# Decoder layer on one core: the feed-forward's last two row tiles transposed by TensorE instead of by DMA

## The diff under test

For tiles 14 and 15 the DMA transposes are gone. GpSimd writes tile 14's integers in two halves, with the power for tile 15 between them; TensorE transposes each half (8 blocks) into a PSUM bank, and ACT copies it to SBUF. Tile 15's scaling is done by VectorE in four quarters in place of ACT's one pass; ACT (quarters 0, 2) and GpSimd (1, 3) take off the constant; TensorE transposes each quarter into a bank of its own, and VectorE (0, 2) and ACT (1, 3) copy it out. Tile 14's down product uses the old bank, tile 15's uses bank 0, and it no longer waits for tile 14's `final`. GpSimd's integers of tile 14 move behind the last turn.

```diff
+    turned_a, turned_b = m.ps[:, 4, :].bitcast(BF16), m.ps[:, 6, :].bitcast(BF16)
+    turned_14 = [turned_a, turned_b]
+    turned_15 = [m.ps[:, b, :].bitcast(BF16)[:, 0:C] for b in (5, 3, 2, 1)]
+    last_bank = m.ps[:, 0, :]
+    HF = FF // 2
     def sync(sp):
...
-        for t in range(NT - 3, NT):
-            turn_act(t, t % 2)
-            store(t - 1, (t - 1) % 2, 1)
-        store(NT - 1, 1, 1)
+        turn_act(NT - 3, 1)
+        for t in range(NT - 4, NT):
+            store(t, t % 2, 1)
...
     def tensor(pe):
...
-        for t in (NT - 2, NT - 1):
-            down(t, t % 2, NT // 2)
+        for h in range(2):
+            pe.wait_ge(s_half.sem, h + 1)
+            for k in range(FK // 2):
+                mm = pe.transpose(turned_14[h][:, k * P:(k + 1) * P], act8[0][:, h * HF + k * P:h * HF + (k + 1) * P],
+                                  identb[:])
+            mm.then_inc(s_turned14.sem, 1)
+
+        def last_turned(n):
+            pe.wait_ge(s_int_act.sem if n % 2 == 0 else s_int_pool.sem, n // 2 + 1)
+            for k in range(CK):
+                mm = pe.transpose(turned_15[n][:, k * P:(k + 1) * P], act8[1][:, n * C + k * P:n * C + (k + 1) * P],
+                                  identb[:])
+            mm.then_inc(s_turned15.sem, 1)
+
+        def last_down(bank, acts, n, done, count):
+            pe.wait_ge(done.sem, count)
+            for k in range(n * CK, (n + 1) * CK):
+                mm = pe.matmul(bank, acts[:, k, :], down_w[:, k, :], start=(k == 0), stop=(k == FK - 1))
+            return mm
+
+        wait(pe, s_fin, NT - 3, 1)
+        for n in range(3):
+            last_down(DB, act8t[0], n, s_out14, n // 2 + 1)
+        last_turned(0)
+        last_turned(1)
+        last_down(DB, act8t[0], 3, s_out14, 2).then_inc(s_dn.sem, 1)
+        last_turned(2)
+        last_turned(3)
+        for n in range(IC):
+            mm = last_down(last_bank, act8t[1], n, s_even15 if n % 2 == 0 else s_odd15, n // 2 + 1)
+        mm.then_inc(s_dn.sem, 1)
     def scalar(act):
...
         square(NT - 1, 3)
-        quantise(NT - 1, 1)
+        for h in range(2):
+            act.wait_ge(s_turned14.sem, h + 1)
+            act.copy(act8t[0][:, h * FK // 2:(h + 1) * FK // 2, :].rearrange("p k t -> p (k t)"), turned_14[h]
+                     ).then_inc(s_out14.sem, 1)
+        for n in (0, 2):
+            act.wait_ge(s_scaled15.sem, n + 1)
+            act.activation(act8[1][:, n * C:(n + 1) * C], act32[:, n * C:(n + 1) * C], ACT.Identity,
+                           bias=m.magic[:, 1:2]).then_inc(s_int_act.sem, 1)
+        for n in (1, 3):
+            act.wait_ge(s_turned15.sem, n + 1)
+            act.copy(act8t[1][:, n * CK:(n + 1) * CK, :].rearrange("p k t -> p (k t)"), turned_15[n]
+                     ).then_inc(s_odd15.sem, 1)
     def vector(dve):
...
         scale(NT - 1, 1)
         final(NT - 3, 1, NT // 2 - 2)
         scale_b(NT - 1, 1)
-        for t in (NT - 2, NT - 1):
-            final(t, t % 2, NT // 2 - 1)
+        dve.wait_ge(s_half.sem, 2)
+        dve.wait_ge(s_qs.sem, NT)
+        for n in range(IC):
+            nc.vector.tensor_scalar(act32[:, n * C:(n + 1) * C], act_w[1][:, n * C:(n + 1) * C], qs[:], MAGIC,
+                                    ALU.mult, ALU.add).then_inc(s_scaled15.sem, 1)
+        for n in (0, 2):
+            dve.wait_ge(s_turned15.sem, n + 1)
+            nc.vector.tensor_copy(act8t[1][:, n * CK:(n + 1) * CK, :].rearrange("p k t -> p (k t)"), turned_15[n]
+                                  ).then_inc(s_even15.sem, 1)
+        final(NT - 2, 0, NT // 2 - 1)
+        final(NT - 1, 1, NT // 2 - 1, last_bank)
     def gpsimd(pool):
...
             weigh(t, 3, r)
-            if after:
+            if after and more:
                 integers(t - 1, 1 - r, after=last and final_first)
...
+        wait(pool, s_a32, NT - 2, 1)
+        wait(pool, s_dn, NT - 4, 1)
+        integers_of(0, 0, HF, s_half)
         power(r4, var, s_var, s_r4, NT - 1)
-        integers(NT - 1, 1)
+        integers_of(0, HF, FF, s_half)
+        for n in (1, 3):
+            pool.wait_ge(s_scaled15.sem, n + 1)
+            integers_of(1, n * C, (n + 1) * C, s_int_pool)
```

More of the change, by code:

```diff
@@ L1037, in ffn @@
     d_place = sig("d_place", 16)
+    s_half, s_turned14, s_out14, s_scaled15, s_int_act, s_int_pool, s_turned15, s_even15, s_odd15 = (
+        sig(n) for n in ("half14", "turned14", "out14", "scaled15", "int_act", "int_pool", "turned15", "even15",
+                         "odd15"))
     d_o = [sig("d_o0"), sig("d_o1")]
@@ L1327, in scale_b, with final @@
                                     ).then_inc(s_fd.sem, 1)
-        def final(t, r, stores):
+        def final(t, r, stores, bank=DB):
             wait(dve, s_dn, t, 1)
@@ L1333, in final @@
                 dve.wait_ge(d_o[r].sem, stores * 16)
-            nc.vector.scalar_tensor_tensor(ot[r][:], DB, fd[r][:], row(t), ALU.mult, ALU.add).then_inc(s_fin.sem, 1)
+            nc.vector.scalar_tensor_tensor(ot[r][:], bank, fd[r][:], row(t), ALU.mult, ALU.add).then_inc(s_fin.sem, 1)
         def turn(t, r, after=True, last=True, rows=True, more=True, pair=0, stores=0, final_first=True):
@@ L1450, in gpsimd, with integers_of @@
         schedule(turn, pool.Fori)
+        def integers_of(r, a, b, done):
+            nc.gpsimd.tensor_scalar(act8[r][:, a:b], act32[:, a:b], 1.0, -MAGIC, ALU.mult, ALU.add
+                                    ).then_inc(done.sem, 1)
+        wait(pool, s_a32, NT - 2, 1)
+        wait(pool, s_dn, NT - 4, 1)
+        integers_of(0, 0, HF, s_half)
         power(r4, var, s_var, s_r4, NT - 1)
-        integers(NT - 1, 1)
+        integers_of(0, HF, FF, s_half)
+        for n in (1, 3):
+            pool.wait_ge(s_scaled15.sem, n + 1)
+            integers_of(1, n * C, (n + 1) * C, s_int_pool)
     return sync, tensor, scalar, vector, gpsimd
```

## The program it belongs to

```python
def bit_linear(x, w):
    xq = activation_quant(x)      # rows scaled to integers in -128..127, and back
    wq = weight_quant(w)          # ternary weights
    return jnp.einsum('bsh,oh->bso', xq, wq)

def _L0_ffn_ref(x, w_gate, w_up, w_down, subln_weight):   # x: 8 x 256 rows of 512
    gate = bit_linear(x, w_gate)                           # 512 -> 2048
    up = bit_linear(x, w_up)
    activated = up * jnp.square(jax.nn.relu(gate))
    activated = subln(activated, subln_weight)             # rms norm over 2048, weighted
    return bit_linear(activated, w_down)                   # 2048 -> 512

x = x + _L0_attn_ref(_layernorm(x), ...)
x = x + _L0_xattn_ref(ctx_2048, ctx_2048, _layernorm(x), ...)
x = x + _L0_ffn_ref(_layernorm(x), ...)
```

## The kernel as it stood

| what | value |
|---|---|
| median of 3 runs | 653.18 us (651.61 to 656.78) |
| the profiled execution's own time | 651.45 us |
| its span in the profile | 649.7 us |
| TensorE busy | 584.2 us, 90% |
| VectorE, ACT, GpSimd busy | 484.3, 457.4, 363.0 us |
| transpose of the activation, issue to landing, median of 16 | 4.4 us |

### Its profile

One profiled execution on the slowest core, in us unless ns is written; L12 is line 12 of the kernel. 1 busy time (PEld: TensorE's weight loads), 2 busy tenths in 40 slices (PEclk: granted clock), 3 DMA queues, 4 the chain that ended last, 5 costly groups with the idle time before them and its releaser, 6 DMA issues.

```text
span 649.7 us, 10218 instructions
## 1 busy us (share of the span) xinstructions
PE 584.2 (90%) x2590; PEld 325.8 (50%) x2590; DVE 484.3 (75%) x936; ACT 457.4 (70%) x783; POOL 363.0 (56%) x327
## 2 busy tenths in 40 slices
PE   5699999999999987979999999965799999999975
PEld 3354453635454542467777777742344434444432
DVE  2737778778878765447877877888889989989860
ACT  1164677676666774178898898864788888888960
POOL 1043626254453625457777777743577777777761
PEclk9889999999999995999999999997899999999997
DMA  8774255546474642055665665532153543533424
GB/s 295 229 226 116 67 118 175 129 161 167 152 212 118 190 106 80 25 159 156 183 181 165 178 185 160 168 88 76 31 106 97 98 99 97 121 97 83 98 66 101
DMA packets 87976, 87.08 MB, mean 134 GB/s; under 512 B 46288, under 2 KB 62160, under 8 KB 87824
## 3 DMA queue, kind: packets, MB, share of 16 engines
q1 hardware_dynamic: 87952, 86.81, 49.2%
HBM read 51.71 MB, written 4.28 MB: 86 GB/s over the span
## 4 chain that ended last, share of the span: by engine, by line
PE 28%; POOL 8%; DVE 8%; issue 6%; DMA 4%; ACT 1%; DVEq 0%; POOLq 0%; SPq 0%; ACTq 0%
PE ps L784 20%; PE ps L1154 5%; POOL big L1411 3%; PE ps L1169 3%; DMA act8t<-ys 3%; POOL ys L1419 2%; DVE toep L1296 2%; DVE st L1248 1%; DVE qo L837 1%; DVE ot L1334 1%; POOL r L1407 1%; DVE x_all L1243 1%; DMA toep<-krows 1%; POOL xq L1426 1%; ACT kv L1193 0%
## 5 line engine op out<-in xcount | busy, mean ns | idle before, releaser
L784 PE MATMUL ps<-kv,toep 128*128 128x288 f32 x640 | 155.8, 406 | 2.0 <-PEq L1482 1.1
L784 PEld LDWEIGHTS ps<-kv,toep 128*128 128x128 f32 x640 | 121.4, 190 | 36.5 <-issue 3.2
L1169 PE MATMUL ps<-wt,xqt 128*128 128x512 bf16 x512 | 120.5, 386 | 13.1 <-DVE toep L1296 6.7
L716 POOL TENSOR_TENSOR pts<-big 128x512 f32<-128x512 f32 x64 | 84.9, 1336 | 58.5 <-ACT big L434 58.2
L434 ACT ACTIVATE big<-ps,kscale 128x512 f32<-128x512 f32 x128 | 85.7, 687 | 43.2 <-PE ps L273 41.2
L1411 POOL TENSOR_TENSOR big<-toep,wst 128x512 f32<-128x512 f32 x64 | 82.7, 1294 | 51.5 <-DVE toep L1296 50.9
L1169 PEld LDWEIGHTS ps<-wt,xqt 128*128 128x128 bf16 x512 | 49.4, 99 | 75.9 <-DVE toep L1296 13.0
L273 PE MATMUL ps<-qx,kx 128*128 128x512 f32 x128 | 76.9, 626 | 9.7 <-DMA qx<-kv 7.9
L837 DVE TENSOR_REDUCE qo<-big 128x2048 f32 (+1 forms) x32 | 72.3, 2259 | 0.0
L593 DVE RECIPROCAL yt<-ps 128x256 f32<-128x256 f32 (+1 forms) x24 | 54.8, 2285 | 20.4 <-PE ps L293 20.4
L1154 PE MATMUL ps<-wt,act8t 128*128 128x512 bf16 x256 | 59.8, 388 | 10.9 <-DMA act8t<-ys 10.0
(11 more groups left out here) (127 smaller groups left out, 964.0 us busy)
## 6 DMA issues: line engine op xcount, KB each, us to landing
qx<-kv SPq DMA_DIRECT2D x128, 128.0 KB, 2.4
wst<-in_wall SPq DMA_DIRECT2D x12, 1024.0 KB, 7.1
wst<-in_wall SPq DMA_DIRECT2D x48, 256.0 KB, 3.6
toep<-krows SPq DMA_DIRECT2D x32, 256.0 KB, 3.6
ctx<-in_ctxt SPq DMA_DIRECT2D x32, 192.0 KB, 2.5
qo<-in_xt SPq DMA_DIRECT2D x8, 512.0 KB, 3.9
out_y<-ot SPq DMA_DIRECT2D x16, 256.0 KB, 2.2
conv_part<-qo SPq DMA_DIRECT2D x14, 256.0 KB, 2.8
```

What stands on the lines that cost most here:

```text
L716: nc.gpsimd.tensor_tensor(pts[:, n % 6, :], pt[:, 0, kv, gp * C:(gp + 1) * C], pt[:, 1, kv, gp * C:(gp + 1) * C], ALU.add).then_inc(s_ps.s ...
L784: mm = pe.matmul(m.ps[:, LB * r + lb, :].rearrange("p (b s) -> p b s", s=WIDE)[:, :, 0:PAIRS], m.toep[r][:, d * P:(d + 1) * P], m.kv[r][:, ...
L1169: mm = pe.matmul(bank[:, n % 2, :], xqt[r][:, k, :], wt[:, k, n * C:(n + 1) * C], start=(k == 0), stop=(k == CK - 1))
```

## On the chip

New time over old: 0.9934, so faster.

The kernel with the change took 648.73 us, the median of 14 runs (645.48 to 652.48), beside 652.42 us before (649.87 to 656.78, 14 runs). The medians differ by 3.7 us. The ratio of the two sets of runs is 0.9934, with a 95% interval of 0.9913 to 0.9956, which is 4.3 us less (2.9 to 5.7 us). In the profile the gain has to be read from the tail alone. The profiled execution has a span of 647.7 us beside 649.7 us, but it comes to the tail about 2.3 us later, since it ran slower in parts that the change doesn't touch. TensorE's first transposes of the feed-forward start at 441.39 us before and at 442.36 us after, and VectorE's pass over `fd` for tile 12 at 604.37 and 606.64 us, so the whole lag is there before the last turns.

What follows compares the result with a forecast made beforehand. A chain of waits in the last 20 us sets the end; 7.3 us of products plus 1.7 us of transposes end it 4.4 us earlier, about 2 us less if the clock is low; mean gain 3.4 us, so 649.7 us (646.8 to 652.6).

Steps and rivals of the forecast that it cites:

- two terms: On TensorE in the tail: 32 down products at the fast pace, 7.3 us, and 16 transposes in between, about 1.7 us.
- the price of the clock: At the first half of the tail's down products: a low clock takes back about 2 us of the 4.4 us.
- the end of tile 14's integers: On GpSimd in the tail: the second half of tile 14's integers put at 632.1 us, with tile 15's power between the halves.
- its transposes: On TensorE in the tail: the transposes of the second half of tile 14's integers, put at 633 us.
- its copy: On ACT in the tail: the copy of tile 14's second half after its transposes, put at 634.1 us.
- The half pass on GpSimd: Tile 14's integers on GpSimd: half of the 1.90 us pass, taken as 0.95 us.
- the copy of 1,024 columns by ACT: ACT's PSUM copy in the tail: about 1.1 us, estimated from 0.59 us for 512 columns.
- 32 products at the fast pace: On TensorE in the tail: the down products of tiles 14 and 15, put at 7.3 us.
- the sixteen transposes between them: On TensorE, in between the tail's 32 down products: about 1.7 us, an estimate.
- the case that didn't come: Tail with no low clock: products end near 642 us, the final add near 642.8 us, 4.4 us earlier.
- the case that came: Tail with the clock low at the first half of the products, as before: about 2 us of the 4.4 us go back.
- The feared case: Tail: slow PSUM copies and transposes queue ACT's integers behind them, tile 15's products wait for every piece; about 656 us.

## Review

### Why the prediction was right in time and mechanism, with two terms too large and the price of the clock too high

**The main cause.** The change took 0.9934 of the time before (interval 0.9913 to 0.9956), about 4.3 us less, because tile 14's DMA transpose no longer stands on the path. The times here are read from the tail of one profiled execution of each kernel, from the start of ACT's last square (of tile 15's last chunk), which all kernels have, to the end of the last residual add: 17.93 us before, 13.63 us with the change. Tile 14's down products begin 3.82 us into it with the change and 7.14 us before, 3.32 us earlier. With that transpose put back, and GpSimd's integers for it in one pass again, all else of the change kept, the kernel took 652.72 us, 0.9994 of the time before (interval 0.9971 to 1.0016): no gain was left that shows. In that run the transpose took 5.05 us from issue to landing and the products began 7.23 us into the tail; of the 4.65 us that its tail was longer than with the change, 3.41 us are that later start and 1.24 us a longer spell at the low clock. Tile 15's sixteen transposes, 0.90 us, still stood behind the wait there; had they been done during it, up to about 0.9 us of the gain might have been left, an estimate, and that order wasn't run.

**The rest of the sum.** From the start of the products to the end of the last add it is 10.79 us before and 9.81 us after, so the remaining gain is 0.98 us. Four parts make it up within 0.01 us. The wait of 0.93 us for the add between the two groups of products is gone. So is the fresh start of the second group, 0.16 us (sixteen products took 3.63 us behind the wait and take 3.47 us in an unbroken run). Sixteen transposes, 0.90 us in the chain, are new. The low clock takes 0.78 us less from the products: before it cost them 1.83 us (5.46 less 3.63), with the change 1.05 us (3.81 us for the first twelve, 2.76 us when extra products kept TensorE busy).

**The parts don't add.** The second bank alone, put into the kernel before, shortened the tail by 1.21 us (651.42 us, 0.9975 of the time before, interval 0.9954 to 0.9997). With tile 15 alone put back on a DMA transpose, 1.49 of the 4.30 us were lost (651.24 us, 0.9964, interval 0.9939 to 0.9989), because its transpose landed 2.29 us after tile 14's products were done; so tile 14's way through TensorE and the bank brought 2.81 us without tile 15's. Tile 14's way alone, with neither of the other two, wasn't run. In the kernel before, tile 15's transpose was issued at 637.02 us and landed about 4.3 us later, some 0.5 us before tile 14's products ended at 641.84 us: it was hidden there, and comes to the front once those products start earlier. Tile 15's turn and the bank shorten what follows tile 14's products; as long as those start late and at the low clock, they buy no more than the sixteen transposes and the longer spell of low clock take back.

**When the products start: right.** In the kernel before's times, the prediction put the end of tile 14's integers at 632.1 us, of its transposes at 633 us and of its copy at 634.1 us, and counted TensorE's products from 633 us on, 3.8 us after the start of ACT's last square (629.24 us). The half pass on GpSimd measured 1.05 us (0.95 predicted), the copy of 1,024 columns by ACT 1.01 us (1.1), and the products began 3.82 us after it.

**What TensorE has to do after that: two terms too large.** The prediction took 7.3 us for 32 products at the fast pace and 1.7 us for the sixteen transposes between them, 9.0 us. With the clock held up by extra products the 32 took 7.1 us and the sixteen transposes 0.90 us, 8.0 us. These two terms were 1.0 us too large, the transposes most of all. That is most of an error of 1.3 us: the tail of that run is 12.20 us, a gain of 5.7 us and not the 4.4 us predicted for a clock that stays up. The other 0.3 us is the start of the products, 3.44 us after that of ACT's last square and not 3.8 us.

**The clock: it fell, and cost less than was put down for it.** The prediction gave 4.4 us if the clock stayed up, about 2 us less if it fell, and forecast 3.4 us, between the two. The clock did fall: it was 0.50 from 635 to 637 us, after a gap in which TensorE did only 0.62 us of transposes. That cost 1.43 us, by the run with extra products in that gap: 1.05 us in tile 14's products and 0.38 us in the eight transposes ahead of them. The gain of 4.3 us in the tail is thus 5.7 less 1.4 us. That it nearly equals the 4.4 us of the case that didn't come is two errors cancelling; for the case that came the prediction's own sum gives about 2.4 us. The time fell inside the range for the right cause, with a forecast gain 0.9 us smaller than the tail's.

**What could have made it slower: it didn't come.** The feared case was that PSUM copies and transposes take several times what the rows say. The copies of 512 columns took 0.42 us on VectorE and 0.59 us on ACT, and the chain holds none of them.

The Trainium skill's page "TensorE: Matmul & The Clock Gate", section "Wait — 56ns, not 53.3ns?", gives 215.7 ns from one 512-column product to the next, and 55.6 ns at 128 columns, at 2.4 GHz, and 426.7 ns at 512 columns at 1.2 GHz. The trace agrees: 3.47 us for 16 is 217 ns, 0.45 us for 8 transposes is 56 ns, and at a granted clock of 0.50 the weight loads of products of 512 columns started 427 ns apart (640.06 to 643.90 us in nine steps, with tile 14 back on the DMA transpose). The Trainium skill's page "VectorE: DVE Perf Modes", section "The three transpose paths", has 390 ns for a 128x128 bf16 block by TensorE and 1,309 ns by DMA. The order agrees with this case, but neither figure gives its sums: eight blocks back to back took 0.45 us on TensorE plus a copy of 1.01 us, so about 2.9 us for sixteen, an estimate, and sixteen by DMA 4.27 to 5.06 us from issue to landing.

### What to carry to other kernels

At the end of a pipeline, where no other work hides it, the latency of a DMA transpose is paid in full, here 5.06 us for tile 14; there TensorE and one PSUM copy can do the same turn in pieces, and the first piece's turn vanishes beside the making of the second. Look for the tile whose turn comes first: here the last tile's turn was mostly hidden behind the other's products, and undoing it cost a third of the gain, while undoing the first cost all of it. Add up a chain of back-to-back products by their rate in an unbroken run, not by the busy time of an isolated group, and read the granted clock at the restart: here a gap with 0.62 us of transposes in it still ended at the low clock, and eleven extra products in it kept the clock up.

### What the hardware showed beyond that

- The clock after idling: before, TensorE stopped at about 628.7 us and the granted clock was still 1.00 over 629 to 633 us; in the run with tile 15 put back on DMA, a wait of 2.29 us left it at 1.00. With tile 14 put back, the idle spell was 7.75 us, and the granted clock was 0.50 over 639.6 to 642.0 us and 0.53 over 642.0 to 644.5 us, in which the twelve products ran that followed it.
- The same DMA transpose of 128 x 2048 bf16 took 5.05 or 5.06 us for tile 14 in three kernels, and 4.27 us for tile 15 in the one that put it back alone.
- VectorE's scaling from SBUF to SBUF took 2.04 us for four passes of 512 columns, so 0.51 us each, and a copy of 512 bf16 columns out of PSUM 0.42 us.
